# A one-core Perceiver layer: the causal mask moved to TensorE's score banks, with three smaller moves

## What was changed

The mask is added by PE: before the score matmuls of a tile, a bf16 identity times a bf16 mask starts both score banks, and the scores accumulate on it. VectorE takes one minimum over both banks of a tile, nothing is written to `nscore`, and the exponentials read the score banks. A score bank is therefore reused only when the exponentials of its tile two before are done. Three further changes: `xbp` and its GpSimd addition go, and bp is added by PE inside the value banks (one float32 identity matmul per tile); the slot gates on PE are made in three parts between the residuals; the gathered tile 0 is copied by ScalarE in place of VectorE, and the two matmuls that kept PE busy ahead of the last gather go. Some PSUM banks are exchanged.

```diff
-    PROBT_BANK = [5, 6, 1, 2]
+    PROBT_BANK = [0, 0, 5, 1]
-    XO_BANK = [0, 7, 3, 4]
+    XO_BANK = [3, 7, 0, 4]
-    XNT1_BANK = [1, 5, 1, 5]
-    QKV_BANK = [6, 2, 0, 7]
+    XNT1_BANK = [5, 1, 5, 1]
+    QKV_BANK = [6, 2, 7, 0]
...
-        bank = [ctx.enter_context(nc.psum_tensor(f"bank{i}", [128, 512], F32)) for i in range(8)]
+        banks = ctx.enter_context(nc.psum_tensor("banks", [128, 8, 512], F32))
+        bank = [banks[:, i, :] for i in range(8)]
...
-            pool.wait_ge(s["x_in"], 16)
-            pool.wait_ge(s["rows_in"], 16)
-            g.tensor_tensor(xbp[:], x_sb[:], row_sb[:, 0, :].rearrange("p (o d) -> p o d", o=1).to_broadcast([128, S, D]),
-                            ALU.add).then_inc(s["xbp_done"], 1)
...
-                a.activation(prob[:, t, h], nscore[:, t, h], ACT.Exp, bias=nbias[:, t, h:h + 1], scale=nrstd[:, t:t + 1],
+                a.activation(prob[:, t, h], bank[SCORE_BANK[t][h]][:, 0:B], ACT.Exp, bias=nbias[:, t, h:h + 1], scale=nrstd[:, t:t + 1],
...
-                for t, lo, b in ((1, 0, GATHER_BANK[1]), (3, 4, GATHER_REST)):
+                for t, lo, b in ((0, 0, GATHER_BANK[0]), (1, 0, GATHER_BANK[1]), (3, 4, GATHER_REST)):
...
             def masked(t):
-                dve.wait_ge(s["mask_done"], 1)
                 dve.wait_ge(s["score_ps"], t + 1)
-                for h in range(XH):
-                    v.tensor_tensor_reduce(out=nscore[:, t, h], in0=bank[SCORE_BANK[t][h]][:, 0:B], in1=mask[:, h],
-                                           scale=1.0, scalar=3.0e38, op0=ALU.add, op1=ALU.min,
-                                           accum_out=nmax[:, t, h:h + 1]).then_inc(s["score_done"], 1)
-                dve.wait_ge(s["score_done"], XH * (t + 1))
+                first = SCORE_BANK[t][0]
+                v.tensor_reduce(nmax[:, t], banks[:, first:first + XH, 0:B], AX.X, ALU.min).then_inc(s["score_done"], 1)
+                dve.wait_ge(s["score_done"], t + 1)
                 v.tensor_scalar(nbias[:, t], nmax[:, t], rstd[0][:, t:t + 1], None, ALU.mult).then_inc(s["nbias_done"], 1)
...
-                for t in (0, 2, 3):
+                for t in (2, 3):
...
+            def future_keys(t):
+                pe.wait_ge(s["ident_b_done"], 1)
+                pe.wait_ge(s["mask_done"], 1)
+                if t == 1:
+                    pe.wait_ge(s["key_done"], 2)
+                elif t >= 2:
+                    pe.wait_ge(s["exp_done"], XH * (t - 1))
+                for h in range(XH):
+                    mm(bank[SCORE_BANK[t][h]][:, 0:B], ident_b[:], mask_b[:], start=True, stop=False, skip_group_check=True)
+
             def scores(t):
                 pe.wait_ge(s["key_done"], 2 if t else 1)
                 pe.wait_ge(s["query_done"], t // 2 + 1)
-                if t >= 2:
-                    pe.wait_ge(s["score_done"], XH * (t - 1))
                 for h in range(XH):
                     r = slice(h * DK, (h + 1) * DK)
-                    last = mm(bank[SCORE_BANK[t][h]][:, 0:B], queryT[r, t], keyT[r, t], start=True, stop=True)
+                    last = mm(bank[SCORE_BANK[t][h]][:, 0:B], queryT[r, t], keyT[r, t], start=False, stop=True, skip_group_check=True)
...
             def values(i):
...
+                pe.wait_ge(s["rows_in"], 16)
+                pe.wait_ge(s["ident_done"], 1)
                 for t in (2 * i, 2 * i + 1):
-                    last = mm(bank[VP_BANK[i]][:, t % 2 * XH * D:(t % 2 + 1) * XH * D], ctx_sb[:, t], fold_sb[:].rearrange("p h d -> p (h d)"),
-                              start=True, stop=True)
+                    out_t = bank[VP_BANK[i]][:, t % 2 * XH * D:(t % 2 + 1) * XH * D]
+                    mm(out_t, ctx_sb[:, t], fold_sb[:].rearrange("p h d -> p (h d)"), start=True, stop=False, skip_group_check=True)
+                    last = mm(out_t[:, 0:D], ident[:], row_sb[:, 0, :], start=False, stop=True, skip_group_check=True)
...
             def probs_turned(t):
-                pe.wait_ge(s["score_done"], XH * (3 if t < 2 else 4))
+                if t == 1:
+                    pe.wait_ge(s["probT_done"], 1)
...
             residual(0)
+            pe.wait_ge(s["gate_done"], 1)
+            slot_gates(0)
             residual(1)
             turn(2)
+            slot_gates(1)
             residual(2)
             residual(3)
-            pe.wait_ge(s["gate_done"], 1)
-            slot_gates(0, G * S)
+            slot_gates(2)
...
                 gather(t)
-                if t < S - 1:
+                if t < S - 2:
                     keep_warm(GATHER_WARM)
```

More of the change, by code:

```diff
@@ L111, in perceiver_layer @@
         ident = sb("ident", [128, 128])
-        mask = sb("mask", [128, XH, B])
+        mask_b = sb("mask_b", [128, B], BF16)
+        ident_b = sb("ident_b", [128, 128], BF16)
         half = sb("half", [128, S])
@@ L136, in perceiver_layer @@
         xnT = [None] + [sb(f"xnT{i}", [128, S, B]) for i in (1, 2)]
-        xbp = sb("xbp", [128, S, D])
-        nscore = sb("nscore", [128, S, XH, B])
         nmax = sb("nmax", [128, S, XH])
@@ L190, in perceiver_layer @@
         names = """xT_in wqk_in wvp_in small_in wqc_ps wqc_done key_ps key_done query_ps query_done fold_ps nrstd_done
-        nbias_done bias_done centre_zeroed centre_done
+        nbias_done bias_done ident_b_done centre_zeroed centre_done
         owner_zeroed owner_low owner_pad x_in ctx_in ws_in rows_in most_done res_done out_done acc_done
         ident_zeroed ident_done  half_done ones_b_done tri_done iota_done eps_done
-        rstd_done idx_done mask_zeroed mask_done slot_done xbp_done tor_zeroed tor_done pick_done pickw_done
+        rstd_done idx_done mask_zeroed mask_done slot_done tor_zeroed tor_done pick_done pickw_done
         gate_done      qkv_done expr_done x2b_done fold_done vp_ps vp_done vp_late
@@ L251, in _ @@
                    allow_small_or_imprecise_dtypes=True).then_inc(s["slot_done"], 1)
-            g.memset(mask[:], 0.0).then_inc(s["mask_zeroed"], 1)
+            g.affine_select(out=ident_b[:], in_=ones_b[:], compare_op=ALU.is_equal, fill=0.0, base=0,
+                            pattern=[[-1, 128]], channel_multiplier=1).then_inc(s["ident_b_done"], 1)
+            g.memset(mask_b[:], 0.0).then_inc(s["mask_zeroed"], 1)
             pool.wait_ge(s["mask_zeroed"], 1)
-            g.affine_select(out=mask[:], in_=mask[:], compare_op=ALU.is_ge, fill=BIG, base=0,
-                            pattern=[[0, XH], [-1, B]], channel_multiplier=1).then_inc(s["mask_done"], 1)
+            g.affine_select(out=mask_b[:], in_=mask_b[:], compare_op=ALU.is_ge, fill=BIG, base=0,
+                            pattern=[[-1, B]], channel_multiplier=1).then_inc(s["mask_done"], 1)
             g.memset(ident[:], 0.0).then_inc(s["ident_zeroed"], 1)
@@ L487, in residual_a @@
                 dve.wait_ge(s["xo_ps"], t + 1)
-                v.scalar_tensor_tensor(out=x1a[:, t], in0=bank[XO_BANK[t]][:, 0:D], scalar=rsum[:, t, 0:1], in1=xbp[:, t],
+                v.scalar_tensor_tensor(out=x1a[:, t], in0=bank[XO_BANK[t]][:, 0:D], scalar=rsum[:, t, 0:1], in1=x_sb[:, t],
                                        op0=ALU.mult, op1=ALU.add).then_inc(s["x1a_done"], 1)
@@ L531, in _ @@
             dve.wait_ge(s["rows_in"], 16)
-            dve.wait_ge(s["xbp_done"], 1)
             for w in range(S + 1):
@@ L724, in values @@
                     pe.wait_ge(s["code_done"], 1)
+                pe.wait_ge(s["rows_in"], 16)
+                pe.wait_ge(s["ident_done"], 1)
                 for t in (2 * i, 2 * i + 1):
-                    last = mm(bank[VP_BANK[i]][:, t % 2 * XH * D:(t % 2 + 1) * XH * D], ctx_sb[:, t], fold_sb[:].rearrange("p h d -> p (h d)"),
-                              start=True, stop=True)
+                    out_t = bank[VP_BANK[i]][:, t % 2 * XH * D:(t % 2 + 1) * XH * D]
+                    mm(out_t, ctx_sb[:, t], fold_sb[:].rearrange("p h d -> p (h d)"), start=True, stop=False, skip_group_check=True)
+                    last = mm(out_t[:, 0:D], ident[:], row_sb[:, 0, :], start=False, stop=True, skip_group_check=True)
                 last.then_inc(s["vp_ps"], 1)
+            future_keys(0)
             scores(0)
+            future_keys(1)
             scores(1)
@@ L741, in _ @@
                 .then_inc(s["bqkv_ps"], 1)
+            future_keys(2)
             scores(2)
@@ L747, in _ @@
                 .then_inc(s["rank_ps"], 1)
+            future_keys(3)
             scores(3)
@@ L825, in _, with slot_gates @@
                     bias_1(t + 1)
-            def slot_gates(n0, n1):
-                for n in range(n0, n1):
-                    k, t = n // S, n % S
+            def slot_gates(k):
+                for t in range(S):
+                    n = k * S + t
                     e0 = min(GROUPS[k][0], E - 3)
                     last = mm(bank[GATE_BANK][0:width(k), 3 * n:3 * n + 3], chunk(t, k), gate[:, t, e0:e0 + 3], start=True, stop=True)
-                if n1 == G * S:
+                if k == G - 1:
```

(6 more changed lines are left out.)

## The computation

```python
# cross attention, 2 heads of 64, one causal mask; LN is layernorm
q, k, v = heads(LN(x) @ Wq.T), heads(ctx @ Wk.T), heads(ctx @ Wv.T)
scores  = q @ k.T / 8 + triu(ones, k=1) * -1e13
x = x + (softmax(scores) @ v) @ Wp.T + bp
# self attention across the 4 tiles, 16 heads of 8, with a toroidal bias
x = x + selfattn(LN(x))
# mixture of 8 experts, 2 per row, 128 -> 512 -> gelu -> 128
x = x + experts(LN(x), w1, w2, weights, indices) + bias
```

## Where the time went without the edit

| what | value |
|---|---|
| device time, median of 3 | 70.91 us |
| profiled execution: time, span | 70.28 us, 68.5 us |
| PE busy | 59.6 us (87%) |
| VectorE busy | 37.3 us (54%) |
| ScalarE busy | 24.4 us (36%) |
| GpSimd busy | 11.6 us (17%) |
| mean granted TensorE clock | 0.995 |
| chain that ended last | PE 63%, VectorE 22%, issue 7%, ScalarE 2% |

### One profiled run, no edit

How to read it: one execution, slowest core, us unless ns; L and a number is a source line. 1 busy time by engine, 2 the same in 40 slices (tenths; PEclk the granted TensorE clock), 3 DMA queues, 4 the chain that set the end, 5 groups by cost and what they waited for, 6 DMA issues and landing times.

```text
span 68.5 us, 1139 instructions
## 1 busy us (share of the span) xinstructions
PE 59.6 (87%) x366; PEld 47.8 (70%) x368; DVE 37.3 (54%) x133; ACT 24.4 (36%) x64; POOL 11.6 (17%) x43
## 2 busy tenths in 40 slices
PE   5999885997799959999798999999999999969700
PEld 1258634774555519999696559999999999959500
DVE  1006599879999899999987780011124011321630
ACT  0604229499224636400317305632450522500000
POOL 5881674000444000000006600000000000000000
PEclk9999999999999999999999999999999999999998
DMA  0699999999600000000000000000000000000033
GB/s 0 231 353 367 221 359 416 421 419 409 273 24 0 0 0 10 0 0 0 0 0 0 5 0 0 10 0 0 0 0 0 0 0 0 0 0 10 0 88 89
DMA packets 3240, 6.34 MB, mean 93 GB/s; under 512 B 416, under 2 KB 1696, under 8 KB 3232
## 3 DMA queue, kind: packets, MB, share of 16 engines
q1 hardware_dynamic: 2800, 5.71, 23.3%
q10 hardware_dynamic: 432, 0.52, 2.3%
HBM read 5.97 MB, written 0.26 MB: 91 GB/s over the span
## 4 chain that ended last, share of the span: by engine, by line
PE 63%; DVE 22%; issue 7%; ACT 2%; DVEq 0%
PE bank L926 14%; PE bank L913 14%; PE bank L691 6%; PE bank L938 4%; PE bank L886 3%; DVE qk L520 3%; DVE pv L585 3%; PE bank L862 3%; PE bank L726 3%; DVE sc L527 2%; PE bank L700 2%; PE bank L814 2%; PE bank L809 2%; PE bank L687 2%; PE bank L933 2%
## 5 line engine op out<-in xcount | busy, mean ns | idle before, releaser
L391 ACT ACTIVATE hid<-bank 128x336 f32<-128x336 f32 x16 | 7.2, 451 | 10.7 <-PE bank L913 9.6
L926 PE MATMUL bank<-hid,w_sb 128*128 128x168 f32 x64 | 10.5, 307 | 0.5 <-DVE yT L641 0.5
L641 DVE COPY yT<-bank 128x168 f32<-128x168 f32 x8 | 2.7, 333 | 14.8 <-PE bank L926 14.8
L913 PE MATMUL bank<-xg,w_sb 128*128 128x168 f32 x64 | 10.3, 307 | 0.2 <-issue 0.2
L926 PEld LDWEIGHTS bank<-hid,w_sb 128*128 128x128 f32 x64 | 9.4, 190 | 0.7 <-issue 0.7
L913 PEld LDWEIGHTS bank<-xg,w_sb 128*128 128x128 f32 x64 | 9.4, 190 | 0.4 <-issue 0.4
L302 POOL TENSOR_TENSOR rstd<-mv,half 128x1 f32<-128x1 f32 x4 | 2.2, 551 | 14.9 <-DVE mv L501 14.9
L691 PE MATMUL bank<-const-float32-0.0 128*32 128x512 f32 (+1 forms) x6 | 3.8, 807 | 0.8 <-PEq L1026 0.8
L322 ACT ACTIVATE prob<-nscore,nbias,nrstd 128x128 f32<-128x128 f32 x8 | 3.9, 490 | 1.2 <-DVE nbias L449 1.1
L862 PE MATMUL bank<-ident,pv 128*128 128x128 f32 x32 | 4.1, 275 | 0.0
L648 DVE TENSOR_TENSOR ys<-bank,slot_gate 126x512 f32<-126x512 f32 (+1 forms) x4 | 2.1, 554 | 3.5 <-PE bank L933 3.5
(11 more groups left out here) (121 smaller groups left out, 106.1 us busy)
## 6 DMA issues: line engine op xcount, KB each, us to landing
w_sb<-in_w SPq DMA_DIRECT2D x8, 512.0 KB, 10.7
row_sb<-in_rows SPq DMA_DIRECT2D x1, 384.0 KB, 6.1
ws_sb<-in_w_self SPq DMA_DIRECT2D x1, 320.0 KB, 5.2
ctx_sb<-in_ctxT SPq DMA_DIRECT2D x1, 256.0 KB, 3.1
xT_sb<-in_xT ACTq DMA_DIRECT2D x1, 256.0 KB, 4.2
x_sb<-in_x SPq DMA_DIRECT2D x1, 256.0 KB, 4.4
out<-acc SPq DMA_DIRECT2D x2, 128.0 KB, 2.5
wqk_sb<-in_w_qk ACTq DMA_DIRECT2D x1, 128.0 KB, 3.4
```

The source lines that it names most:

```text
L391: a.activation(hidr[:, e % 2, 2 * c:2 * c + 2], bank[HR_BANK[e % 2][c]][:, 0:2 * WIDE].rearrange("p (c n) -> p c n", c=2), ACT.Gelu).then_ ...
L641: v.tensor_copy(yT[:, :, e], bank[YT_BANK][:, 0:WIDE].rearrange("p (t n) -> p t n", n=CELL)).then_inc(s["yT_done"], 1)
L913: last = mm(bank[HR_BANK[e % 2][c // 2]][:, c % 2 * WIDE:(c % 2 + 1) * WIDE], w1_sb[:, e, c * 128:(c + 1) * 128], xg[:, e].rearrange("p t ...
L926: last = mm(bank[YT_BANK][:, 0:WIDE], w2_sb[:, e, c], hidr[:, e % 2, c], start=(c == 0), stop=(c == FC - 1))
```

## Forecast, written ahead of the run

Up to 15 us PE's fixed order was taken to bound the kernel, then VectorE, with the experts PE alone. Terms +0.25 +0.1 +0.87 -0.35 = +0.87 us, shaded to +0.7, gave 71.6 us, range 70.2 to 72.7.

## Timing with the edit

New time over old: 1.0295, so slower.

The changed kernel takes 71.73 us (median of ten runs, 71.51 to 72.20) against 70.18 us before (ten runs, 69.19 to 71.96). The runs of before scatter, so the ratio, 1.0295 (95% interval 1.025 to 1.0339), is taken over the quicker five of them, with a mean of 69.74 us, and the profiled execution of before, 70.28 us, lies just above these. The change costs 1.55 us by the two medians and about 2.0 us by that ratio.

The account below looks back on a forecast made before the run.

Parts of the forecast that it names:

- The freed nbias: First exponentials: they wait about 1.0 us while GpSimd's xbp addition and VectorE's nbias overlap; that wait goes with xbp.
- What spent it: Scores 3: they now wait for tile 1's exponentials, about 11.5 us, so PE's chain starts 0.25 us later than before.
- bp on PE: Between scores 3 and the end of the values: four identity matmuls of 0.22 us each add 0.87 us.
- mask matmuls: PE work before the second half of the values is ready: about 0.1 us added.
- The slot gates: Slot gates on PE: they lie beside VectorE work and bring nothing.
- The gather: At the gather: dropped matmuls and one VectorE copy less give about 0.35 us back together.
- The sum: Whole kernel: +0.25 +0.1 +0.87 -0.35 = +0.87 us, shaded to +0.7, giving 71.6 us.
- shaded off for the earlier exponentials: Whole kernel: the sum of +0.87 us was lowered to +0.7 because the exponentials come earlier.
- Within 2%: Whole kernel: time within 2% of the kernel before, chance 0.60; slower by over 2% had 0.26, faster 0.14.

## Looking back

### Why the prediction was right in its time and only half right in its reasons

**The main cause.** The change is slower because the mask on PE ties the reuse of a score bank to the exponentials that read it, no longer to VectorE's minimum. PE's fixed order puts the third and fourth tiles' scores ahead of the QKV weights and the value banks, so the wait delays all that follows. After the change VectorE had its minimum over the second tile at 9.57 us, but ScalarE ended the exponentials of that tile at 10.98 us, and only then could PE use the banks again. With the mask alone put back on VectorE, and PE's program kept as long as in the changed kernel, the time is 70.39 us against 71.73: 1.34 us, two thirds of the 2.0 us behind the ratio of 1.0295 (most of the 1.55 us by the medians). With the mask left on PE and only the banks exchanged so that the wait is shorter, the first residual comes 0.82 us sooner after the first scores. The rest of the 1.34 us (the mask's matmuls, 0.27 us ahead of the last scores, and what that exchange left of the wait) was not split further.

**The freed nbias, right.** GpSimd's x + bp held VectorE's first nbias (the bias of the exponentials) from 9.01 to 10.24 us; without it nbias takes 0.23 us. The Trainium skill, "SBUF — State Buffer", section "Who interferes with whom", states that VectorE and GpSimd share a pair of SBUF ports, that a VectorE instruction such as `tensor_scalar`, which makes nbias, can enter a mode that uses the pair, and that whichever engine issues first then holds it for its whole instruction. The trace agrees with the blocking: nbias started 0.06 us after GpSimd's addition and ended 0.02 us after it. Which mode nbias ran in no run here shows. GpSimd's addition had itself waited 0.83 us for a transfer, so it came ahead of nbias by little; whether it did in the other runs of the kernel before, no trace shows.

**What spent it, right, but under-priced.** The prediction had the new wait start PE's chain 0.25 us later than before, for it netted the wait against the microsecond won. Counted from the first scores it came 0.43 us later. Counted to the scores themselves, behind the mask's matmuls, it is 0.70 us. And the netting hid which change was to blame: when the mask was put back, most of the won microsecond stayed won and paid for the bp matmuls. From the first scores (7.65 us) to the first residual (15.75 us) that kernel took 8.10 us against 8.00 before, bp's matmuls included, and the three other changes together came out at 1.0089 times the kernel before, against 1.0295 with the mask.

**bp on PE, right.** Four matmuls of 0.22 us were forecast at 0.87 us; on the chain after each is 0.22 us, and with bp back on GpSimd (after the last nbias) the first residual comes 0.89 us sooner after the first scores. With the mask matmuls the stretch to the end of the values grew by 1.04 us, forecast 0.97; the 0.1 us in that forecast for the mask matmuls came from no row, and the two ahead of the last scores took 0.27 us. In device time taking bp off PE gave only 0.35 us (71.38 us), with x landing 0.28 us later in that run.

**The slot gates, wrong.** "They lie beside VectorE work and bring nothing" looked at PE alone. Put between the residuals, they delay PE's turning of the last slots; ScalarE's program has the copy of those ahead of the self attention's first exponential, and VectorE idles 0.35 us for that exponential. From the first products to the weighing of the values it took 8.45 us in place of 8.00, and 8.01 with the gates put back behind the residuals. Work beside the critical path reached it through the order of another engine's program. In device time the gates' price was not confirmed: with them put back the runs took 71.62, 72.20 and 72.62 us (and one 123.03).

**The gather, right.** 0.35 us back were forecast, 3.99 less 3.68 is 0.31.

**The sum.** 71.6 us was forecast and 71.73 measured, and that nearness is luck: it was a rise of 0.7 us on 70.91, the median of three runs; with ten runs the kernel before stands at 70.18, and the rise is 1.55, or 2.0 by the ratio. The missing part is the slot gates' 0.45 us, an unforeseen 0.16 us between the residuals and the products, the 0.17 us shaded off for the earlier exponentials, which had no ground, and 0.3 us of small misses in the wait, the values and the gather; that is 1.08 us, and with the 0.7 forecast makes the 1.79 us of the chain, of which the unlike starts and ends of the two profiled runs leave 1.48. The 0.16 us go with the mask: with it put back that stretch took 6.95 us, as before, and with it on PE 7.11. VectorE's fourth residual starts that much later; what holds it no run shows. "Within 2%" had the largest chance, and the measured 2.95% lies outside it.

### What to carry to other kernels

When an operation is moved so that a later engine reads a buffer directly, ask first who released that buffer before and who does now: here VectorE's pass was 0.1 us shorter per tile, and the bank of the second tile was held 1.41 us beyond it, until ScalarE had made the exponentials of the first two tiles, four of 0.46 us each. Price each change against the kernel without it, not only as a net sum; a gain that one change wins and another spends hides both. Look at what an engine's program has ahead of the critical instruction, even when the engine has slack.

### What the runs showed of the hardware

**The end of PE's program.** Two experiments took 1.5 and 2.2 us more outside the span than the two kernels compared. These are their spans, that with the mask put back and that with bp off PE:

```profile
core 0: 68.8 us, clock 0.987
```

```profile
core 0: 69.0 us, clock 0.999
```

Their profiled times were 72.15 and 73.01 us. With 20 and 18 PE instructions added in a branch that never ran, 70.35 and 71.39 us, for spans of 68.5 and 69.4 us.

So 1.5 and 2.1 us of device time (71.92 to 70.39 and 73.44 to 71.38, the medians) hung on how long PE's program is, not on what it did. The Trainium skill, "Runtime: NRT & Kernel Launch", section "Instruction fetch mechanics", says that instructions are fetched in blocks of 16 KiB, that crossing a block is mostly hidden, and that a taken branch to a place outside the two blocks held forces a fetch before execution goes on. The traces show only a part of that. With the mask put back a 16 KB instruction transfer ran at 68.73 to 70.00 us, and the resetting of semaphores stood still from 69.96 to 71.43 us; with bp off PE it stood still from 69.06 to 71.45 us. But a transfer of that size ran at that place in the two kernels compared as well, where nothing stood still, and the pauses ended 1.4 us after the transfers. So the length of the program is shown as the cause, and what the engines waited for is not. The lesson for an experiment: compare time and span before believing either.

**The key matmuls at the start.** The four of them took 1.43 us on the chain before and 1.56 with the exchanged score banks; one alone took 555 ns in the mean before against 380 ns after (groups by line, 4 to 7.9 us; busy us, mean ns), with the same operands:

```profile
L700 PE MATMUL bank<-ctx_sb,wqk_sb 128*128 128x256 f32 x4 | 1.6, 555 | 0.0
```

```profile
L693 PE MATMUL banks<-ctx_sb,wqk_sb 128*128 128x256 f32 x4 | 1.0, 380 | 0.0
```

The trace's records of the granted clock begin at its full level, 2.4 GHz, at 6.4 us in the run of before, at 5.1 us in that of after and at 6.6 us with the exchanged banks, and the matmuls of the two groups above are short from there on. PE had been busy since 0.8 us in each of them. The first scores of these three runs start at 7.82, 7.27 and 7.95 us, a scatter about as large as several of the terms above. Why the moment differs was not tried.
